# Experts three and four turned by VectorE blocks, layer 0 of two batches as three rounded products

## The diff under test

Four parts. For experts three and four (`e` = 2, 3) the transposes on TensorE are taken out; VectorE turns 32x32 blocks of the normalized rows, sixteen transfers of 64 KB each put the blocks in their places, ScalarE makes the high parts from there and VectorE the low parts. The columns are then in another order, which the silu and the product of gate and up undo by their access patterns. Layer 0 of batches 2 and 3 is made of three rounded products, whose parts GpSimd makes from W0 and the context. The row index store of the last batch goes from SyncE's queue to ScalarE's, and the gather of its first tile moves up one place on GpSimd. With these, some steps change places on VectorE and ScalarE, and waits of TensorE that others imply are dropped.

```diff
+            def l0_parts(n, loaded, raw, parts):                       # GpSimd
+                pool.wait_ge(loaded, 16)
+                nc.gpsimd.tensor_copy(parts[:, HI, :], raw).then_inc(l0_hi, 1)
+                pool.wait_ge(l0_hi, n + 1)
+                nc.gpsimd.tensor_tensor(parts[:, LO, :], raw, parts[:, HI, :].bitcast(F32), ALU.subtract)\
+                    .then_inc(l0_lo, 1)
...
+            w0_parts()
+            ctx_parts(1, 3)
+            ctx_parts(2, 2)
             h_low(1, 0)
...
             def layer0(b, c):                                          # TensorE
                 n = KC * b + c
+                if b >= 2:
+                    if c == 0:
+                        pe.wait_ge(l0_lo, 3)
+                    for j, (w, v) in enumerate(TERMS):
+                        last = nc.tensor.matmul(bank[Z_BANK[n]][:, :], W0p[:, w, c * P:(c + 1) * P], ctxp[b][:, v, :],
+                                                start=(j == 0), stop=(j == 2))
+                    last.then_inc(h_done, 1)
+                    return
...
+            def block_xn(e, b):                                        # VectorE
+                dve.wait_ge(xn_made, B * e + b + 1)
+                if e == 2:
+                    dve.wait_ge(up_done, B)
+                else:
+                    dve.wait_ge(xn_moved[0], 16 * 16)
+                nc.vector.transpose(blocks[:, :, b, :], xn[:, b, :].rearrange("p (j t) -> p j t", t=Q))\
+                    .then_inc(xn_blocked, 1)
+
+            def moved_low(e, k):
+                dve.wait_ge(xnT_hi, B * e + k + 1)
+                nc.vector.tensor_tensor(xnT[:, (e - 1) % 2, k, LO, :], acts_raw[:, (e - 1) % 2, k, LO, :],
+                                        xnT[:, (e - 1) % 2, k, HI, :].bitcast(F32), ALU.subtract).then_inc(xnT_lo, 1)
...
+            def move_xn(e):                                            # SyncE
+                if e == 2:
+                    sp.wait_ge(y_done, E * B)
+                else:
+                    sp.wait_ge(up_done, 2 * KC)
+                sp.wait_ge(xn_blocked, B * (e - 1))
+                for i in range(P // Q):
+                    for q in range(P // Q):
+                        src = blocks[Q * i:Q * (i + 1), :, :, :].rearrange("r (k q) b t -> r k q (b t)", q=P // Q)
+                        sp.dma_start(acts_raw[Q * q:Q * (q + 1), (e - 1) % 2, :, LO, i * P:(i + 1) * P],
+                                     src[:, :, q, :]).then_inc(xn_moved[e - 2], 16)
...
+            def moved_xn(e, k):                                        # ScalarE
+                act.wait_ge(xn_moved[e - 2], 16 * 16)
+                nc.scalar.copy(xnT[:, (e - 1) % 2, k, HI, :], acts_raw[:, (e - 1) % 2, k, LO, :]).then_inc(xnT_hi, 1)
...
             normalize(2, 0)                                            # VectorE, order
+            block_xn(2, 0)
...
             normalize(2, 1)
+            block_xn(2, 1)
             first_inner_low(3)
             x2_moments(2, 3)
+            normalize(2, 2)
+            block_xn(2, 2)
+            normalize(2, 3)
+            block_xn(2, 3)
             output(0, 2)
...
             r_low(11)
-            turned_low(2, 1)
             x2_stats(3, 2)
-            turned_low(2, 2)
+            moved_low(2, 0)
+            moved_low(2, 1)
+            moved_low(2, 2)
+            moved_low(2, 3)
             inner_low(1, 0)
...
             pe.wait_ge(in_made, 6)                                     # TensorE, order
             up(1, 3)
-            pe.wait_ge(silu_made, 7)
-            turn_xn(2, 3)
-            pe.wait_ge(xnT_lo, 9)
             pe.wait_ge(out_made, 4)
-            pe.wait_ge(xnT_lo, 10)
-            pe.wait_ge(xnT_lo, 11)
+            pe.wait_ge(silu_made, 6)
             down_of(1, 0)
...
             follow(3, 1)                                               # GpSimd, order
+            gather(3, 0)
             follow(1, 3)
-            gather(3, 0)
...
             y_exp_of(15)                                               # ScalarE, order
+            store_last_f()
             first_silu(0)
```

More of the change, by code:

```diff
@@ L34 @@
 HEXP = 4
+Q = 32
 YB = 3
@@ L453, in build @@
         sil = hexp
+        W0p = ring[:, 8, HI, :].rearrange("p (v d) -> p v d", v=2)
+        ctxp = {2: ring[:, 6, HI, :].rearrange("p (v n) -> p v n", v=2),
+                3: ring[:, 8, LO, :].rearrange("p (v n) -> p v n", v=2)}
         a_abs = yexp[0:H, 1, 0:4 * FO].rearrange("p (j o) -> p j o", j=4)
@@ L462, in build @@
         sb = sb_in(raw)
-        sb("raw_before", [P, BEFORE_WIDE])
+        sb("raw_before_acts", [P, B * E * D])
+        acts_raw = sb("acts_raw", [P, 2, KC, 2, D])
         wide_raw = sb("wide_raw", [P, KC, 2, D])
@@ L474, in build @@
         first.close()
+        again = ExitStack()
+        sb = sb_in(again)
+        sb("again_before", [P, BEFORE_CTX + 4 * KC * P + 2 * D])
+        blocks = sb("blocks", [P, D // Q, B, Q])
+        again.close()
         gsb = sb_in(stack)
@@ L513, in build @@
         Y_BANK = (7, 0, 2, 3, 5, 1, 2, 3, 7, 5, 0, 1, 2, 6, 5, 0)
-        XN_BANK = (4, 3, 3, 3, 2, 5, 3, 4, 4, 5, 1, 2, 6, 4, 3, 0)
+        XN_BANK = (4, 3, 3, 3, 2, 5, 3, 4)
         GATE_BANK = (4, 7, 5, 6, 2, 5, 2, 3, 3, 2, 7, 4, 6, 3, 3, 7)
@@ L542, in build @@
         h_done = sem("h_done")
+        l0_hi = sem("l0_hi")
+        l0_lo = sem("l0_lo")
         h_exp = sem("h_exp")
@@ L563, in build @@
         xn_turned = sem("xn_turned")
+        xn_blocked = sem("xn_blocked")
+        xn_moved = [sem(f"xn_moved{e}") for e in range(2, E)]
         xnT_hi = sem("xnT_hi")
@@ L674, in load_r @@
                         sp.wait_ge(down_done, B * (e + 1))
+                elif r == 6:
+                    sp.wait_ge(h_done, KC * 3)
+                elif r == 8:
+                    sp.wait_ge(h_done, KC * B)
                 kind, c = kind_of(r)
@@ L748, in _ @@
             store_y(12)
-            store_f(3)
             store_y(13)
@@ L760, in _ @@
             again_w()
+            move_xn(2)
             load_r(18)
@@ L770, in _ @@
             load_r(16)
+            move_xn(3)
             store_out(1, 0)
@@ L804, in _, with w0_parts, ctx_parts @@
                                     pattern=[[-1, P]], channel_multiplier=1).then_inc(consts_made, 1)
+            def l0_parts(n, loaded, raw, parts):
[4 more added lines that the diff above has]
+                    .then_inc(l0_lo, 1)
+            def w0_parts():
+                l0_parts(0, w_loaded[0], W0_f[:, :], W0p)
+            def ctx_parts(n, b):
+                l0_parts(n, ctx_loaded[b], ctxT[:, b, :], ctxp[b])
             def r_low(r):
@@ L914, in _ @@
             r_low(13)
+            x2_inverse(3, 2)
             r_low(14)
@@ L917, in _ @@
             r_low(17)
-            x2_inverse(3, 2)
             r_low(18)
@@ L972, in seed, with store_last_f @@
                 nc.scalar.copy(bank[Y_BANK[n]][:, :], b1_rows[:, :]).then_inc(y_seeded, 1)
+            def store_last_f():
+                act.wait_ge(f_made, E * B)
+                act.dma_start(f_rows[B - 1], f_row[:, B - 1, :]).then_inc(f_stored[B - 1], 16)
             def y_exp_of(n):
@@ L989, in turned_xn @@
                 else:
[L990 to L995, removed]
+                    act.wait_ge(y_done, E * (B - 1))
                     nc.scalar.copy(xnT[:, (e - 1) % 2, :, HI, b * P:(b + 1) * P], turned).then_inc(xnT_hi, 1)
+            def moved_xn(e, k):
+                act.wait_ge(xn_moved[e - 2], 16 * 16)
+                nc.scalar.copy(xnT[:, (e - 1) % 2, k, HI, :], acts_raw[:, (e - 1) % 2, k, LO, :]).then_inc(xnT_hi, 1)
             def first_silu(b):
@@ L1023, in silu_of @@
                     act.wait_ge(h_lo_pool, KC * B - len(H_LO_DVE))
-                nc.scalar.activation(sil[:, c, :], bank[GATE_BANK[n]][:, :], ACT.Silu).then_inc(silu_made, 1)
+                gated, dst = bank[GATE_BANK[n]][:, :], sil[:, c, :]
+                if e >= 2:
+                    gated = gated.rearrange("p (i b t) -> p b i t", b=B, t=Q)
+                    dst = dst.rearrange("p (b i t) -> p b i t", b=B, t=Q)
+                nc.scalar.activation(dst, gated, ACT.Silu).then_inc(silu_made, 1)
             def inner_high(e, c):
@@ L1165, in _ @@
             r_high(10)
-            turned_xn(2, 0)
             inner_high(1, 0)
@@ L1172, in _ @@
             inner_high(1, 1)
-            turned_xn(2, 1)
-            turned_xn(2, 2)
+            moved_xn(2, 0)
+            moved_xn(2, 1)
+            moved_xn(2, 2)
+            moved_xn(2, 3)
             inner_high(1, 2)
-            turned_xn(2, 3)
             silu_of(1, 3)
@@ L1181, in _ @@
             r_high(15)
-            turned_xn(3, 0)
             r_high(16)
             silu_of(2, 0)
+            moved_xn(3, 0)
+            moved_xn(3, 1)
+            moved_xn(3, 2)
+            moved_xn(3, 3)
             r_high(17)
             silu_of(2, 1)
-            turned_xn(3, 1)
             inner_high(2, 0)
-            turned_xn(3, 2)
```

(71 more changed lines are left out.)

## The program it belongs to

```python
feat = einsum('nf,hfo->hno', x, W)            # layer 0: W0, 128 -> 512; layer 1: W1, 512 -> 512
e = leaky_relu(self[:, :, None] + neigh[:, None, :]) + MASK_VAL * (1.0 - adj)     # MASK_VAL = -1e10
out = elu(einsum('hnm,hmo->hno', softmax(e), feat) + b)
# a graph per batch:  x = x + layer1(layer0(ctx))
x4 = layernorm(x).reshape(B, 128, 4, 512)
gate, up = split(einsum('bgeh,ehd->bged', x4, gate_up_proj))
x = x + einsum('bgei,eih->bgeh', silu(gate) * up, down_proj)
```

## Baseline

| | before |
|---|---|
| time, median of three runs | 211.8 us |
| profiled execution: span | 210.6 us |
| TensorE (PE) busy | 203.1 us, 96% |
| VectorE (DVE) busy | 147.5 us, 70% |
| GpSimd (POOL) busy | 103.8 us, 49%; nothing from 2.5 to 23.8 us |
| ScalarE (ACT) busy | 99.6 us, 47% |
| VectorE busy from 100 to 140 us | 32.9 of 40 us |
| TensorE's longest waits for another engine | 1.5 us (start), 0.6 us (layer 0, at 11.3), 0.6 us (expert one's last block, at 89.8) |
| store of 256 KB to the y table, issue to landing | 3.8 us (median) |
| load of 1 MB of x in the first 40 us | 13.4 us (median) |

### Its profile

The page is one execution under the profiler, slowest core; times in us unless marked ns, Lnnn a source line. Parts: engine busy times, 40 slices in busy tenths (PEclk is TensorE's granted clock), DMA queues, the critical chain, the costliest instruction groups (busy, mean ns, idle before and its releaser), DMA issues.

```text
span 210.6 us, 2742 instructions
## 1 busy us (share of the span) xinstructions
PE 203.1 (96%) x890; PEld 159.0 (76%) x890; DVE 147.5 (70%) x298; ACT 99.6 (47%) x157; POOL 103.8 (49%) x82
## 2 busy tenths in 40 slices
PE   7989999999999999989999999999999999999991
PEld 2448667787788788778888888888888888888870
DVE  0399999979978664899867988862775642841832
ACT  3699999978954544114280323622543420132100
POOL 2000489686975768785769270629041044238200
PEclk9999999999999999999999999999999999999999
DMA  6999939266792916729998279653433644620106
GB/s 186 382 421 409 421 116 251 71 191 196 112 230 34 212 67 81 115 61 250 336 312 249 30 238 373 267 193 97 107 145 126 277 138 160 159 95 0 50 0 205
DMA packets 15201, 38.77 MB, mean 184 GB/s; under 512 B 2768, under 2 KB 2768, under 8 KB 14160
## 3 DMA queue, kind: packets, MB, share of 16 engines
q1 hardware_dynamic: 12080, 34.10, 46.6%
q0 software_dynamic: 2816, 4.20, 13.1%
q10 hardware_dynamic: 288, 0.26, 0.5%
HBM read 30.16 MB, written 8.40 MB: 183 GB/s over the span
## 4 chain that ended last, share of the span: by engine, by line
PE 55%; DMA 18%; DVE 11%; issue 5%; ACT 5%; POOL 4%; POOLq 0%; SPq 0%
PE bank L1709 31%; PE bank L1723 16%; DMA x_sb<-y_table,ff_row 7%; DMA y_table<-val 4%; DMA ff_row<-f_table,f_row 4%; POOL x_sb L833 3%; DMA wide_raw<-in_W_t 3%; PE bank L1670 3%; PE bank L1696 3%; PE bank L1659 3%; DVE val L1262 2%; DVE top L1268 2%; DVE found L1272 2%; DVE hexp L1243 2%; ACT hexp L946 1%
## 5 line engine op out<-in xcount | busy, mean ns | idle before, releaser
L1709 PE MATMUL bank<-acts,ring 128*128 128x512 f32 x288 | 67.9, 391 | 0.0
L1709 PEld LDWEIGHTS bank<-acts,ring 128*128 128x128 f32 x288 | 53.7, 188 | 11.1
L1645 PE MATMUL bank<-wide,acts 128*128 128x512 f32 x192 | 48.1, 405 | 0.2 <-DVE acts L1251 0.2
L808 POOL TENSOR_TENSOR ring<-ring_raw,ring 128x1024 fp32r<-128x1024 f32 x13 | 32.3, 2487 | 28.9 <-ACT ring L939 19.4
L1645 PEld LDWEIGHTS bank<-wide,acts 128*128 128x128 f32 x192 | 35.8, 188 | 11.1 <-issue 3.6
L1723 PE MATMUL bank<-ring,wide 128*128 128x512 f32 x144 | 34.1, 392 | 0.0
L833 POOL DMA_INDIRECT x_sb<-y_table,ff_row x16 | 27.3, 1709 | 11.3 <-DMA ff_row<-f_table,f_row 4.6
L1723 PEld LDWEIGHTS bank<-ring,wide 128*128 128x128 f32 x144 | 26.8, 188 | 5.5
L939 ACT CAST ring<-ring_raw 128x1024 fp32r<-128x1024 f32 x24 | 25.1, 1053 | 8.7 <-DMA ring_raw<-in_gate_up_t 6.6
L1670 PE MATMUL bank<-ring,first_xnT 128*128 128x512 f32 x96 | 23.5, 395 | 0.6 <-DVE first_xnT L1303 0.6
L814 POOL TENSOR_TENSOR acts<-hexp,acts 128x512 fp32r<-128x512 f32 x8 | 10.8, 1443 | 22.1 <-ACT acts L963 22.1
(11 more groups left out here) (85 smaller groups left out, 235.3 us busy)
## 6 DMA issues: line engine op xcount, KB each, us to landing
ring_raw<-in_gate_up_t SPq DMA_DIRECT2D x16, 512.0 KB, 6.4
x_sb<-in_x SPq DMA_DIRECT2D x4, 1024.0 KB, 13.4
ring_raw<-in_down_t SPq DMA_DIRECT2D x8, 512.0 KB, 6.7
y_table<-val SPq DMA_DIRECT2D x16, 256.0 KB, 3.8
out<-x_sb SPq DMA_DIRECT2D x16, 256.0 KB, 4.2
val<-in_x SPq DMA_DIRECT2D x4, 1024.0 KB
ctxT<-in_ctx_t SPq DMA_DIRECT2D x4, 256.0 KB, 6.9
wide_raw<-in_W_t SPq DMA_DIRECT2D x2, 512.0 KB, 7.3
```

The lines of the kernel that those rows point to most:

```text
L808: nc.gpsimd.tensor_tensor(ring[:, r % RING, LO, :], ring_raw[:, r % RING, LO, :], ring[:, r % RING, HI, :].bitcast(F32), ALU.subtract).the ...
L1645: last = nc.tensor.matmul(bank[Y_BANK[n]][:, :], hT[:, b % 2, c, w, t * P:(t + 1) * P], W1p[:, c, v, :], start=False, stop=(c == KC - 1 an ...
L1709: last = nc.tensor.matmul(bank[(UP_BANK if half else GATE_BANK)[KC * e + c]][:, :], ring[:, r % RING, w, col:col + P], xnT[:, (e - 1) % 2, ...
```

## Forecast, written ahead of the run

TensorE was taken to bound the kernel, busy 203.1 of 210.6 us. Savings of 4.3 to 4.9 us, less 1 us lost at the down projection and in VectorE's queue, left 3.6 us; likeliest 208.2 us, range 205.8 to 212.8.

## Measured

Run time went up by 2.2%.

The changed kernel takes 219.45 us, the median of six runs (216.08 to 221.74), against 212.87 us before in the same comparison (211.53 to 217.14). The ratio of 1.022, with a 95% interval of 1.017 to 1.027, compares undisturbed runs only (216.08 and 218.24 us after, four of 211.53 to 212.95 us before), which is why it lies under the ratio of the two medians. The kernel is slower, by 1.7 to 2.7%. The forecast was 208.2 us.

What follows compares the result with a forecast made beforehand.

Steps and rivals of the forecast that it cites:

- TensorE bounds the kernel and the transposes come off it: Whole kernel: TensorE busy 203.1 of 210.6 us; eight transpose groups of 0.35 us go, saving 2.8 us.
- Layer 0 as rounded products saves 1.5 us: Layer 0: three rounded products cost 0.69 us against 0.88 us for a float32 product; 0.19 us times eight, 1.5 us.
- The 0.6 us wait of expert one's last block: Expert one's last block: its 0.6 us wait for input may go, as its gather and subtraction come earlier.
- The moved data is ready 10 to 13 us after the blocks: Before expert two's down projection: turns done near 115, moves perhaps 7 to 10 us, copies and subtractions 3: ready at 125 to 128.
- About 1 us is lost at the down product: Expert two's down projection, about 124.5 us: 1 us lost to an inner subtraction behind four others and VectorE's fuller queue.
- Expert four has slack: Expert four's first gate product: it comes near 156 us, with slack for the moved data.
- The way to the other side: Strongest slower case: moves take 13.4 us, down projection waits 5 us, early VectorE delays add 1; 213.5 us (slower: chance 0.18).

## Looking back

### Why the prediction was wrong

The main cause of the slowdown is the order of steps on VectorE and ScalarE. Each works through one fixed list, and the change put steps that wait for the moved data of a later expert ahead of steps that TensorE needs sooner. TensorE waited 3.4 us at expert two's down product and 2.4 us at expert three's up product, and the half clock behind the first wait cost another 1.7 us. With steps of these lists alone in another order, and the transfers as they are, the ratio to the kernel before went from 1.022 to 0.982 (0.976 to 0.988).

**TensorE bounds the kernel and the transposes come off it: right, and sized too low.** TensorE's waits before sum to 3.1 us (the forecast has under 3), and hardly any lies behind 91 us. The forecast took 0.35 us for each of eight groups, 2.8 us. With the steps in another order, and no wait behind 100 us any more, TensorE's stretch from expert two's third gate product to the end is 3.3 us shorter than before, and only seven groups lay in it: 0.47 us each, some 3.8 us for eight. The step from a group to the products behind it is 0.35 us, but the twelve products behind it then take 2.86 us and not 2.72. A group's whole price is read by comparing 12 products with it (120.89 to 124.10, 3.21 us) and 12 without.

**Layer 0 as rounded products saves 1.5 us: the products did, the kernel didn't.** A block with nine other products takes 2.72 us instead of 2.95, so 0.23 us are saved for each and not 0.19, and TensorE's first transpose comes 1.6 us earlier. With layer 0, the store and the gather changed and the turning put back, 0.5 us of that are left by expert two's first gate, 50 us later; TensorE waits in between for normalized rows (1.1 us) and for an inner product (0.7 us), each made by VectorE. That these are late because of the stores and fetches of rows in memory is likely but not shown. The ratio was 0.999 (0.996 to 1.003). The 0.6 us wait of expert one's last block, which the forecast thought might go, did go in the changed kernel, but waits of 0.8 and 0.4 us came beside it.

**The moved data is ready 10 to 13 us after the blocks: too short, and by the wrong mechanism.** The forecast worked with bytes, 7 to 10 us for 1 MB, and 3 us for copies and subtractions. The transfers were done 12.0 us after the last block, because SyncE gave one out about every 0.65 us, sixteen in 10.5 us; the last landed 2.0 us after its issue. Copies and subtractions took 3.1 us, as forecast, so the data was ready 15.1 us after the blocks. That it was ready at 128.5 us, close to the forecast's 125 to 128, is luck: the blocks were turned at 113.4 us and not near 115. With half of the transfers issued by ScalarE they were there after 8.3 us. The Trainium skill, "DMA: Bandwidth & Descriptors", section "Issuing engines are not separate DMA queues", says that issuing from several engines saves only the time it takes to initiate them, usually small relative to the transfer itself. The first half agrees with that run, where the issuing got 4.9 us shorter and the landing came 3.7 us earlier. The second doesn't fit this chain: its issuing is 10.5 us, against 2.5 us (median) from the issue of one transfer to its landing.

**About 1 us is lost at the down product: this step failed.** The forecast saw that the low part stood behind the four subtractions and put their end at 125 to 128 us against TensorE at 124.5. With the 0.7 us of the low part that is a wait of 1.2 to 4.2 us, and the forecast took 1 us. The low part started at 128.5 and TensorE, ready at 125.9, went on at 129.3. The forecast also left out what a wait costs beyond itself: after 3.4 idle us the granted clock was 0.64 over the next 4.7 us, and 45 products took 11.9 us instead of 10.2. The Trainium skill, "TensorE: Matmul & The Clock Gate", Part 1, has the clock drop to half when the engine has been idle and return with work; this trace agrees behind the wait of 3.4 us, while behind the one of 2.4 us the granted clock stayed at 1.00. And the data needn't be late for a wait: with half of the transfers issued by ScalarE they had landed at 121.0 and TensorE still waited 2.2 us, as VectorE's four subtractions stood in front. Some 1.6 us of that came from one of them, which took 2.29 us instead of 0.68 while GpSimd worked.

**Expert four has slack: the data had, the steps behind it hadn't; this step failed too.** The forecast looked at the first product that uses the moved data, near 156 us, and took no loss for expert four. The wait came before, at a product that uses none of expert four's data, expert three's third up product: the silu of expert three's second block stood behind ScalarE's four copies, which waited 9.5 us for the transfers, and TensorE lost 2.4 us. With the silu moved ahead of the copies it lost 3.3 us at expert four's first gate product, not to the moved data, which was ready 1.5 us before TensorE came, but to two weight blocks that stood behind the same copies; with those ahead, 1.3 us to a block behind statistics whose load SyncE had issued late. Each shorter wait had been hidden by the longer one.

**The way to the other side** in the forecast, 213.5 us with a 5 us wait at the down product, was nearest to what happened, in part by luck: its 5 us stood for transfers as slow as a 1 MB load, and what met them were a wait of 3.4 us and a half clock of 1.7 us that it didn't have, with 2.4 us at expert three besides. The waits and the half clock are 3.4 + 1.7 + 2.4 = 7.5 us; less the 3.3 us of the transposes that makes 4.2 of the 4.6 us by which TensorE's stretch grew (89.9 to 94.5). The remaining 0.4 us are mostly the two restarts: the products in front of a wait take 0.16 us more to drain, as 48 of them show (11.04 us to the end, 10.88 to the next row).

### What to carry to other kernels

When work moves from the engine that bounds a kernel to a chain over other engines, list for each of those engines every step that now stands behind a wait for the chain, and ask when TensorE needs that step; the consumer of the moved data may be the only one that has slack. Give a chain of transfers the number of issues times the time of one issue, before bytes. If one wait is taken away, expect the next shorter one of the same kind, and price each wait of TensorE with the half clock that may follow it.

### What the runs showed of the hardware

- An issue on SyncE's queue took 0.60 us, about 0.65 from start to start, for a transfer of 64 KB in runs of 512 bytes, but 0.32 us (median) for a store of 256 KB to the y table and 0.33 to 0.72 us for a load of 1 MB of x. ScalarE's queue took 0.63 us (median) for the 64 KB.
- The length of a wait alone doesn't tell whether the clock falls. After 3.4 and 3.3 us idle it fell to 0.64 and 0.61 on average over the next 4 to 5 us, and after 2.2 us, in the run with two issuing queues, to 0.56 and 0.59 in the two stretches from 128 to 132 us. After 2.4 us idle in the changed kernel it stayed at 1.00: 72 products in 16.5 us, 0.229 us each.
- A 128x512 float32 block turn on VectorE takes 0.71 us, and the product and the silu that undo the column order by their access patterns take what they did (0.68 and 0.59 us).
- A VectorE subtraction of two 128x512 operands that began during GpSimd's low part of a weight block (3.2 us) took 2.28 or 2.29 us instead of 0.68, in four runs. In each it ended 0.55 or 0.56 us after GpSimd's step, nearly its usual whole length, as if it had waited for it. With the turning put back, statistics and a subtraction that read a matmul bank took 0.68 us each beside the same step. In the three runs with other orders it was the low part for the down product that took 2.3 us so, and it was done 0.1 to 0.8 us before TensorE needed it.
